# An attentional factorization machine on one core: no rows fetched by SyncE, field 19 looked up for 18, unread TensorE products

### What is the reference?

```python
emb = jax.vmap(lambda tbl, idx: tbl[idx], in_axes=(0, 1), out_axes=1)(embed_tables, sparse)
bi = emb[:, FIRST, :] * emb[:, SECOND, :]                 # all pairs of 26 fields
a = jax.nn.relu(jnp.einsum('bpd,dh->bph', bi, att_w_w) + att_w_b)
scores = jnp.einsum('bph,ho->bpo', a, att_d_w) + att_d_b
att_weight = jax.nn.softmax(scores, axis=1)
att_out = jnp.sum(att_weight * bi, axis=1)
x = jnp.concatenate([att_out, dense], axis=-1)
out = jax.nn.sigmoid(x @ fin_w + fin_b)
```

### What does the change do?

SyncE's row transfers, their index input and the copy into place go; all four tiles of field 21 are gathered by GpSimd. The second looked-up field is 19 instead of 18. The semaphore of a gathered field is split in two (tiles 0 and 1, tiles 2 and 3), and between the two waits TensorE makes one product into the bank that the transpose is about to overwrite. Seven such products stand at the head of the kernel and eight at the start of each quad. A wait for the last look-up was added ahead of the first `scores_back` of a quad.

```diff
-ROWS_SP = 16
-SP_FIELD = 21
-TILES_SP = (1, 1, 2, 2)
-PLACED = 2
-SP_PLACE = 20
-SP_FIRST = 13
-LOOK = (11, 18)
+LOOK = (11, 19)
+WARM_COLS = 512
+WARM_HEAD = 7
+WARM_QUAD = 4
+def warm_cols(f):
+    return 256 if f <= 10 or f >= 24 else 512 if f >= 17 else 0
...
     def gathers_of(f):
         if f in LOOK:
             return G - LOOK_TILES[LOOK.index(f)]
-        return G - PLACED if f == SP_FIELD else G
+        return G
...
-            for q in range(QUADS):
-                for i in range(PLACED - TILES_SP[q], PLACED):
-                    t = q * G + G - PLACED + i
-                    for p in range(0, P, ROWS_SP):
...
-                        for k in range(ROWS_SP):
-                            sp.dma_start(emb_placed[p + k:p + k + 1, q, i * D:(i + 1) * D],
-                                         stacked[bass.ds(at[k], 1), :]).then_inc(sp_gathered, 16)
-                    tiles += 1
-                    sp.wait_ge(sp_gathered, tiles * P * 16)
-                sp.sem_inc(sp_quads_ready, 1)
...
-                    if q == 0 and f == SP_FIRST:
-                        for n in range(QUADS):
-                            for i in range(PLACED - TILES_SP[n]):
-                                t = n * G + G - PLACED + i
-                                pool.indirect_dma_start(
-                                    emb_placed[:, n, i * D:(i + 1) * D], None, stacked,
-                                    bass.IndirectOffsetOnAxis(ap=rows[:, t, SP_FIELD:SP_FIELD + 1], axis=0),
-                                ).then_inc(placed_gathered, 16)
...
-                        ).then_inc(gathered[f], 16)
+                        ).then_inc(gathered[f][g // HALF], 16)
...
+            def keep_warm(bank, cols_of):
+                nc.tensor.matmul(bank[:, 0:cols_of], ident, par[:, 0:cols_of], start=True, stop=True)
+            for _ in range(WARM_HEAD):
+                keep_warm(first[0], WARM_COLS)
...
                 def transpose_step(f):
+                    if f >= 2:
+                        pe.wait_ge(emb_copied, q * COPIES + (f - 1))
                     if f in LOOK:
                         pe.wait_ge(look_summed, q * len(LOOKED) + tiles_through_look(LOOK.index(f)))
-                    if gathers_of(f):
-                        pe.wait_ge(gathered[f], (q + 1) * (16 * gathers_of(f)))
-                    if f == SP_FIELD:
-                        pe.wait_ge(placed, q + 1)
-                    if f >= 2:
-                        pe.wait_ge(emb_copied, q * COPIES + (f - 1))
+                    if gathers_of(f) > HALF:
+                        pe.wait_ge(gathered[f][0], (q + 1) * (16 * HALF))
+                        if warm_cols(f):
+                            keep_warm(turned[f % 2], warm_cols(f))
+                        pe.wait_ge(gathered[f][1], (q + 1) * (16 * (gathers_of(f) - HALF)))
+                    elif gathers_of(f):
+                        pe.wait_ge(gathered[f][0], (q + 1) * (16 * gathers_of(f)))
                     nc.tensor.transpose(turned[f % 2][:, 0:P], emb[:, f, :], ident).then_inc(transposed, 1)
...
                 def scores_back(n):
                     pe.wait_ge(second_s_done, q * BANKS + (n + 1))
                     if n:
                         pe.wait_ge(score_done, q * FULL + n)
+                    else:
+                        pe.wait_ge(look_masked_done, (q + 1) * len(LOOKED))
...
-                transpose_step(0)
-                transpose_step(1)
+                for f in range(2):
+                    transpose_step(f)
+                    for _ in range(WARM_QUAD):
+                        keep_warm(first[0], WARM_COLS)
...
-                def place_rows():
-                    act.wait_ge(placed_gathered, (QUADS * PLACED - sum(TILES_SP)) * 16)
-                    act.wait_ge(sp_quads_ready, q + 1)
-                    of_quad = emb_placed[:].rearrange("p q d -> p (q d)")[:, bass.ds(q * (PLACED * D), PLACED * D)]
-                    nc.scalar.activation(emb[:, SP_FIELD, PLACED_COLS], of_quad, ACT.Copy).then_inc(placed, 1)
```

More of the change, by code:

```diff
@@ L10 @@
 PAIRS_G = COL_TILES * PAIRS_C
+HALF = G // 2
 TILE = P // COL_TILES
@@ L42, in layout, with attention_fm @@
     return cols, at
-def attention_fm(nc, dense, sparse, tables, params, sp_index, out):
+def attention_fm(nc, dense, sparse, tables, params, out):
     f32, i32 = mybir.dt.float32, mybir.dt.int32
@@ L89, in attention_fm @@
         assert STEP_FIRST + tiles_through_look(n) * len(STEPS) < LOOK[n]
-    assert (LOOK[-1] - 1) * LOOK[-1] // 2 < (GROUPS_B + 2) * PAIRS_G
+    last = STEP_FIRST + LOOK_STEPS - 1
+    assert last * (last + 1) // 2 < (GROUPS_B + 1) * PAIRS_G
     def gathers_of(f):
@@ L94, in gathers_of @@
             return G - LOOK_TILES[LOOK.index(f)]
-        return G - PLACED if f == SP_FIELD else G
-    PLACED_COLS = slice((G - PLACED) * D, G * D)
-    assert FIRST_FIELDS <= SP_FIRST < SP_PLACE < SP_FIELD and len(TILES_SP) == QUADS and max(TILES_SP) <= PLACED
+        return G
     assert G * D == P and B % (P * G) == 0 and RING < GROUPS and 1 < END_GROUPS
@@ L163, in attention_fm @@
         emb = sb("emb", [P, F, G * D])
[L164 to L168, removed]
         look_table = sb("look_table", [P, LOOKS, CHUNKS, CHUNK_ROWS * D])
@@ L226, in attention_fm @@
         rows_ready = sem("rows_ready")
[L227 to L234, removed]
+        gathered = [[sem(f"gathered{f}_{i}") for i in range(2)] for f in range(F)]
         transposed = sem("transposed")
@@ L303, in _ @@
             sp.dma_start(feats[:], dense.rearrange("(p t) n -> p t n", t=T)).then_inc(feats_in, 16)
-            sp.dma_start(sp_ids[:], sp_index).then_inc(sp_ids_in, 16)
             sp.wait_ge(look_table_zero, 1)
@@ L316, in _ @@
                              ).then_inc(look_table_in[n], 16)
-            stacked = tables.rearrange("f v d -> (f v) d")
-            sp.wait_ge(sp_rows_ready, 1)
-            tiles = 0
-            for q in range(QUADS):
-                for i in range(PLACED - TILES_SP[q], PLACED):
-                    t = q * G + G - PLACED + i
-                    for p in range(0, P, ROWS_SP):
-                        _, at = nc.values_load_multi_w_load_instructions(
-                            sp_rows[t:t + 1, p:p + ROWS_SP], engines=(mybir.EngineType.SP,), min_val=0,
-                            max_val=F * V - 1, skip_runtime_bounds_check_because="rows are clamped to their table")
-                        for k in range(ROWS_SP):
-                            sp.dma_start(emb_placed[p + k:p + k + 1, q, i * D:(i + 1) * D],
-                                         stacked[bass.ds(at[k], 1), :]).then_inc(sp_gathered, 16)
-                    tiles += 1
-                    sp.wait_ge(sp_gathered, tiles * P * 16)
-                sp.sem_inc(sp_quads_ready, 1)
             sp.wait_ge(prob_done, 1)
@@ L569, in _ @@
                 for f in range(1, F):
-                    if f == SP_PLACE:
-                        place_rows()
                     done = groups_of(f)
@@ L645, in _ @@
                                     ).then_inc(look_mask_made, 1)
[L648 to L655, removed]
             dve.wait_ge(feats_in, 16)
@@ L818 @@
                                  tables.shape[0], tables.shape[1]),
-        "sp_index": np.ascontiguousarray(np.asarray(r_sparse)[:, SP_FIELD].reshape(P, -1).T),
     }
```

### What does the profiler show before the change?

One profiled execution on the slowest core, in us unless ns is written; L12 is line 12 of the kernel. 1 busy time (PEld: TensorE's weight loads), 2 busy tenths in 40 slices (PEclk: granted clock), 3 DMA queues, 4 the chain that ended last, 5 costly groups with the idle time before them and its releaser, 6 DMA issues.

```text
span 495.1 us, 9135 instructions
## 1 busy us (share of the span) xinstructions
PE 406.5 (82%) x2224; PEld 159.1 (32%) x2224; DVE 302.7 (61%) x439; ACT 123.3 (25%) x309; POOL 357.3 (72%) x382
## 2 busy tenths in 40 slices
PE   0068998998849889999967789999994878999994
PEld 0044333322234433332223433332232433333221
DVE  6043664678663385568854357467876237566885
ACT  1000111153530011134650001115353001113363
POOL 4777777777777777777777777777777777777740
PEclk9999999999969899999986999999996999999998
DMA  7623332222212222232112222232221223232210
GB/s 182 145 13 15 15 14 15 14 15 14 16 15 14 14 14 14 13 13 16 14 14 14 14 13 14 13 15 14 13 14 15 14 14 13 13 13 14 14 8 1
DMA packets 14733, 10.41 MB, mean 21 GB/s; under 512 B 8000, under 2 KB 14448, under 8 KB 14450
## 3 DMA queue, kind: packets, MB, share of 16 engines
q0 software_dynamic: 12096, 6.22, 24.2%
q1 hardware_dynamic: 2320, 3.64, 3.0%
q10 hardware_dynamic: 288, 0.28, 0.2%
HBM read 10.09 MB, written 0.01 MB: 20 GB/s over the span
## 4 chain that ended last, share of the span: by engine, by line
POOL 49%; PE 25%; issue 18%; DVE 4%; DMA 3%; ACT 1%; DVEq 0%; ACTq 0%
POOL emb L362 48%; PE back_s L392 14%; PE first L420 4%; PE sums_f L430 4%; DMA emb<-tables,rows 3%; DVE ring L695 2%; PE turned L412 1%; PE sums_s L444 1%; DVE look_table L604 0%; DVE onehot L675 0%; DVE look_masked L682 0%; POOL emb_placed L351 0%; PE back_f L383 0%; ACT emb_t L515 0%; ACT expd L592 0%
## 5 line engine op out<-in xcount | busy, mean ns | idle before, releaser
L362 POOL DMA_INDIRECT emb<-tables,rows x328 | 309.6, 944 | 100.0 <-issue 97.9
L695 DVE TENSOR_TENSOR ring<-emb_t,turned 128x512 f32<-128x512 f32 (+9 forms) x180 | 193.7, 1113 | 133.9 <-PE turned L412 114.0
L392 PE MATMUL back_s<-look_table,onehot 128*128 128x448 f32 x448 | 190.7, 570 | 16.4 <-DVE onehot L675 11.3
L392 PEld LDWEIGHTS back_s<-look_table,onehot 128*128 128x128 f32 x448 | 85.4, 202 | 89.7 <-issue 68.1
L522 ACT ACTIVATE hidden<-first,par 128x512 f32<-128x512 f32 (+1 forms) x84 | 56.4, 677 | 183.9 <-PE first L420 183.9
L420 PE MATMUL first<-ring,par 128*32 128x512 f32 (+1 forms) x672 | 87.0, 594 | 4.2 <-DVE ring L695 1.8
L430 PE MATMUL sums_f<-ring,par 128*32 128x512 f32 (+1 forms) x672 | 88.9, 582 | 0.0
L412 PE MATMUL turned<-par,emb 128*128 128x128 f32 x104 | 33.2, 321 | 60.4 <-DMA emb<-tables,rows 29.7
L515 ACT ACTIVATE emb_t<-turned 128x128 f32<-128x128 f32 x100 | 27.5, 275 | 154.9 <-DVE ring L695 150.2
L362 POOL DMA_INDIRECT emb<-tables,rows_first x48 | 45.6, 949 | 18.8 <-issue 14.3
L412 PEld LDWEIGHTS turned<-par,emb 128*128 128x128 f32 x104 | 14.8, 143 | 122.0 <-issue 73.7
(11 more groups left out here) (57 smaller groups left out, 103.7 us busy)
## 6 DMA issues: line engine op xcount, KB each, us to landing
emb_placed<-tables SPq DMA_DIRECT2D x768, 0.1 KB
emb<-tables,rows POOLq DMA_INDIRECT x328, 3.6
look_table<-tables SPq DMA_DIRECT2D x2, 1372.0 KB
emb<-tables,rows_first POOLq DMA_INDIRECT x48, 3.7
look_table<-tables SPq DMA_DIRECT2D x2, 183.8 KB
par<-params ACTq DMA_DIRECT2D x1, 255.5 KB, 3.3
ids<-sparse SPq DMA_DIRECT2D x1, 208.0 KB, 2.6
feats<-dense SPq DMA_DIRECT2D x1, 104.0 KB, 3.1
```

Of the source, the lines that this page charges most:

```text
L362: pool.indirect_dma_start(emb[:, f, g * D:(g + 1) * D], None, stacked, bass.IndirectOffsetOnAxis(ap=row, axis=0),).then_inc(gathered[f], 16)
L392: mm = nc.tensor.matmul(looked_rows, onehot[:, c, g * P:(g + 1) * P], look_table[:, n, c, :], start=c == 0, stop=c == CHUNKS - 1)
L695: nc.vector.tensor_tensor(slot[:, at:at + n, :], emb_t[:, i:i + n, :], turned[f % 2][:, 0:P].unsqueeze(1).broadcast_to((P, n, P)), ALU.mul ...
```

### How fast was the old version?

| | |
|---|---|
| time, median of 3 runs | 497.09 us (496.95 to 497.36) |
| time of the profiled execution | 496.94 us |
| its span in the profile | 495.1 us |
| TensorE (PE) matmul busy | 406.5 us, 82% |
| VectorE (DVE) busy | 302.7 us, 61% |
| ScalarE (ACT) busy | 123.3 us, 25% |
| GpSimd (POOL) busy | 357.3 us, 72% |
| chain that ended last | POOL 49%, PE 25%, issue 18%, DVE 4%, DMA 3%, ACT 1% |

### Faster or slower?

The kernel now needs 2.4% more time.

The changed kernel took 508.69 us (median of 9 runs, 507.03 to 513.33) beside 497.23 us for the kernel before (10 runs, 496.89 to 498.08): a ratio of 1.0243, 95% interval 1.0214 to 1.0271. It is 11.5 us slower. The profiled execution took 508.01 us with a span of 506.2 us.

What follows compares the result with a forecast made beforehand. The prediction took GpSimd's back-to-back gathers to pace the kernel, with both chains meeting at the end with little slack. It added 7 us for gathers and 0.9 for products, 7.9 us in all, giving 504.9 us, range 502.8 to 507.8.

Steps and rivals of the forecast that it cites:

- 7 us for the gathers: End of GpSimd's gather stream: six more gathers make the last rows land at about 487.6 us, moving the end some 7 us.
- 0.9 us for products: TensorE's chain from field 17 on: unread products add 0.9 us, from 0 to 3, partly hidden by gathers coming 2.5 us later.
- The step that failed: At the head and early in a quad TensorE waits for rows anyway; only some products from field 17 on cost, 0 to 3 us.
- some three or four fall into TensorE's chain, 0 to 3 us: Of the unread products from field 17 on, three or four lie in TensorE's chain, costing 0 to 3 us.
- The price of one product: On TensorE, one full-height 512-column product was estimated at 0.9 us; a 512-column group of four takes about 1 us side by side.
- Six more at 1.249 us, 7.5 us: On GpSimd, the six tiles SyncE had carried make 384 gathers for 378, adding 7.5 us to the pacing stream.
- a higher clock early in a quad is worth nothing: Last quad: by 417 us TensorE waits for a gather again, so a higher clock before that is not on the path.
- The 3.99 us that it named: Last quad, near 417 us: a DMA of 3.99 us in the chain, cited as TensorE waiting for a gather again.
- The way in which it might have ended faster: On GpSimd, if SyncE's small transfers stretch a gather to 1.249 us, removing them gives 1.21; faster by over 0.2%: chance 0.05.
- The sum for this case: At 1.21 us a gather the stream would end 12 us sooner than forecast, and the time would be about 494 us.

### Why was the prediction wrong?

**The main cause.** The unread products made TensorE the engine that sets the time. With the rows still fetched by SyncE, and so with no gather more than before, the kernel with all of these products took 509.59 us, and the changed kernel took 508.69 us. In the changed kernel TensorE is busy 115.8 of 120.2 us of a quad, and between 60 and 490 us it waits for no row, where it had waited 30.4 us before. The gathers on their own would have cost less: without the products, and with all 384 gathers, it took 505.12 us. So of the 11.5 us the longer row of gathers makes up 7.9, and the products put 3.6 on top.

**The sum was the wrong form.** The prediction added 7 us for the gathers to 0.9 us for products. The two are streams side by side, and the longer one counts:

| | 378 gathers (rows by SyncE) | 384 gathers |
|---|---|---|
| no unread products | 497.2 us | 505.1 us |
| all unread products | 509.6 us | 508.7 us |

Each part alone is slower, by 7.9 and by 12.4 us. Their sum would be 20.3 us; together they cost 11.5 us. With all products in, six gathers more or less make no difference beyond the spread of the runs. In the changed kernel the two streams happen to run at one pace: its inner quads last 120.2 and 120.0 us, and 96 gathers at 1.250 us are 120.0. TensorE has its lag from the first quad (the second quad starts 4.6 us later than with 384 gathers and no unread products, 141.7 against 137.1) and still has 2.5 us of it at the last field's transpose (491.70 against 489.17).

**The step that failed.** The prediction took TensorE's waits for rows as room for nearly all of the unread products. It said that TensorE waits for rows anyway at the head and early in a quad, and that of the products from field 17 on "some three or four fall into TensorE's chain, 0 to 3 us". It looked at the end of the last quad only and never compared the waits with the products. These lines of the kernel before do so for its third quad (its window, with TensorE's busy time first; its waits for rows; the two of them at the quad's start):

```profile
254.05:371.50 117.45, 102.14 (x559) 39.82 (x557) 73.38 (x104) 30.77 (x77) 88.80 (x95) 0.94 0.26 14
PE turned L412 <- DMA emb<-tables,rows: 9.7, 8, 3.4
...
254.91 0.33 PE L412 MATMUL turned<-par,emb 128*128 128x128 f32 x1 [0.56 <-DMA emb<-tables,rows]
258.64 0.47 PE L412 MATMUL turned<-par,emb 128*128 128x128 f32 x1 [3.41 <-DMA emb<-tables,rows]
```

TensorE was idle for 15.3 us of the quad, and 9.7 us of that were waits for rows: 4.0 at the quad's start and 5.7 later. A quad's unread products cover 21.7 us in the trace of the changed kernel, 7.1 at the start and about 15 beside the later waits. Part of that overlaps with neighbouring instructions or is won back by the higher clock, but TensorE's busy time in a quad still rises by 13.5 us (102.1 to 115.6). That is more than the waits for rows, and the 4.4 us of idle time that are left are mostly waits for VectorE, which stay. So TensorE's quad gets longer, the lag goes from each quad into the next, and no wait for rows remains to absorb it: with all products and the rows still by SyncE the second, third and fourth quad start 4.2, 7.95 and 9.1 us later than in the kernel before. In the last quad of the changed kernel not three or four of the products from field 17 on stand in the chain that ended last, but all eight: six of about 1.06 us and two of 0.63, 7.6 us.

The term that the prediction put at 0.9 us on top of the gathers, 0 to 3, measured 508.69 - 505.12 = 3.6 us, and alone, without the six gathers, it is 12.4 us. The price of one product was right: 0.9 us was estimated, and four of them take 3.60 us.

**The gathers.** Six more at 1.249 us, 7.5 us: right. The last one started 7.75 us later, and the changed kernel without its unread products was 7.9 us slower than the kernel before. But in the changed kernel this is not what sets the end: the last field's rows would have allowed its transpose at 488.1 us at the latest (the last gather's start at 483.71 and the 4.4 us that lay between the two before), and it ran at 491.70.

**The clock.** The prediction held that a higher clock early in a quad is worth nothing, because TensorE waits for a gather again at 417 us. That wait was short. The 3.99 us that it named run from the gather's issue to its landing; TensorE itself was idle for 0.77 us before the transpose that needed these rows:

```profile
417.65 0.32 PE L412 MATMUL turned<-par,emb 128*128 128x128 f32 x1 [0.77 <-DMA emb<-tables,rows]
```

For the kernel with its rows by SyncE the statement holds all the same: with the products at the head and a quad's start alone, the mean granted clock rose from 0.958 to 0.978 and the time stayed at 496.95 us beside 497.14. In the changed kernel the premise is gone, since there is no such wait any more. The Trainium skill, page "TensorE: Matmul & The Clock Gate", section "Why this matters for your kernels", advises to avoid idle gaps of TensorE so that it keeps its full clock. The traces agree on the clock and not on a gain: with all products it rose from 0.958 to 0.983, and the kernel took 508.69 us instead of 497.23. What was gained in clock was bought with more instructions than TensorE had waits for.

**The way in which it might have ended faster** was that SyncE's small transfers stretch a gather. They do not: 1.250 us a gather without them, 1.249 with them. The sum for this case was off as well: 336 gathers shorter by 0.039 us are 13.1 us and not 12, and 12 us less than 504.9 is 492.9 and not 494.

**What stays open.** In which quad the eight products at the start cost their 8.1 us, when those beside the waits are there too, was read from single profiles and differs between them. The products before field 11 and those from field 17 on were not run apart. How the 13.5 us of added busy time split into overlap and clock was not measured by itself.

### What carries over to other kernels?

Work added to fill an engine's waits is free only as far as those waits go. Add up the added durations per period of the pacing stream and compare them with the waits for that stream, place by place, before calling them free: 7.1 us in a quad with 9.7 us of such waits cost nothing, about 15 us cost 4.4 us over the kernel, and 21.7 us cost 12.4. The engine's whole idle time is too generous a measure: 15.3 us of it would have let the 15 us pass. Where two streams run side by side, costs on the two do not add; take the longer one, and test each part of a change against the other stream's floor. A higher granted clock on an engine that waits for another is worth nothing, as 0.958 to 0.978 with no change in time shows.

### What did the runs show of the hardware that was not expected?

The kernels with all unread products vary from run to run as the others do not. The changed kernel's runs went from 507.03 to 513.33 us, a spread of 1.2%, and with its products but the rows still by SyncE from 506.62 to 511.22; the kernel before stayed within 0.3%. Being paced by TensorE is not enough for it: with the rows by SyncE and no products at a quad's start TensorE had 74% of the chain, and four runs lay between 501.34 and 501.75 us. The granted clock goes along: of the changed kernel the run with the shortest span had 505.2 us at a mean clock of 0.985, the longest 511.5 us at 0.973. The windows of its profiled execution (us and instructions of TensorE, its weight loads, VectorE, ScalarE and GpSimd, then granted clock, DMA share, GB/s) show where it falls, after the 2.8 us wait for the one-hot matrices near a quad's start:

```profile
150.00:155.00 5.00, 2.18 (x11) 1.26 (x9) 4.14 (x7) 0.28 (x1) 3.77 (x4) 0.90 0.25 13
155.00:160.00 5.00, 5.00 (x13) 2.67 (x12) 1.44 (x3) 0.14 (x1) 3.77 (x4) 0.76 0.25 13
...
390.00:395.00 5.00, 2.18 (x13) 1.49 (x12) 3.95 (x7) 0.28 (x1) 3.77 (x4) 1.00 0.27 13
395.00:400.00 5.00, 5.00 (x17) 2.77 (x16) 1.63 (x3) 0.28 (x1) 3.77 (x4) 1.00 0.27 13
```

The same program with the same 2.18 us of work in 5 us lost the clock in the second quad (0.90, then 0.76) and kept it in the fourth (1.00). A mean of 0.76 in 5 us is read here as a mix of the two levels, 2.4 and 1.2 GHz. The Trainium skill, page "TensorE: Matmul & The Clock Gate", section "Part 1: The HAM clock gate (the "warmup" mystery)", lists these two as the states of the clock. The changed kernel without its unread products agrees: a group of four products took 1.71 us shortly after a wait of 2.66 us for rows and 0.86 us a little later. That such falls are what spreads the runs fits these numbers and was not tested by a run of its own.
